# Four first weight parts split over two queues behind one activation tile, and the last sequence's own products moved by one head

## What was changed

The first block's weight parts 2 and 3 are no longer issued by ScalarE's queue behind parts 0 and 1; SyncE's queue issues them between tile 0 and tile 1 of `xt`. The own products of the last sequence are called after one of the remaining heads instead of two.

```diff
             sp.dma_start(xt[:, 0], t["xt"][0]).then_inc(xt_in[0], 16)
+            half, n = BLOCK_ORDER[0]
+            for k in range(KT // 2, KT):
+                sp.dma_start(w_raw[:, 0, k], t["wqkv"][half, n, :, k]).then_inc(w0_in[k], 16)
             for tile in range(1, 4):
                 sp.dma_start(xt[:, tile], t["xt"][tile]).then_inc(xt_in[tile], 16)
@@
             for j in range(ALL_PAIRS - OUT_LAG, ALL_PAIRS):
-                if j == ALL_PAIRS - OUT_LAG + 2:
+                if j == ALL_PAIRS - OUT_LAG + 1:
                     own_values(UNITS - 1)
                 output(j // PAIRS, j % PAIRS)
@@
             half, n = BLOCK_ORDER[0]
-            for k in range(KT):
+            for k in range(KT // 2):
                 act.dma_start(w_raw[:, 0, k], t["wqkv"][half, n, :, k]).then_inc(w0_in[k], 16)
```

## The computation

```python
q = jnp.einsum('bsd,ed->bse', x, Wq).reshape(bsz, seqlen, HQ, D)
k = jnp.einsum('bsd,ed->bse', x, Wk).reshape(bsz, seqlen, HK, D)
v = jnp.einsum('bsd,ed->bse', x, Wv).reshape(bsz, seqlen, HK, D)
q = _rope(_rmsnorm(q, q_norm_w), pos)
k = _rope(_rmsnorm(k, k_norm_w), pos)
k_all = jnp.concatenate([kc, k], axis=1)   # kc, vc: 512 cached keys and values
v_all = jnp.concatenate([vc, v], axis=1)
...
probs = jax.nn.softmax(scores, axis=-1)
o = jnp.einsum('bhqk,bkhd->bqhd', probs, v_all)
return jnp.einsum('bse,de->bsd', o.reshape(bsz, seqlen, HQ * D), Wo)
```

## The kernel as it stood

| what | value |
|---|---|
| median of 3 runs (lowest, highest) | 1438.11 us (1436.14, 1440.64) |
| profiled execution: time, span | 1437.2 us, 1435.3 us |
| TensorE busy / VectorE / ScalarE | 98% / 77% / 68% of the span |
| TensorE on the chain that ended last | 88% of the span |
| granted TensorE clock | 1.0 |
| `w_raw` parts of block 0: issue to landing, min / median / max | 4.6 / 7.4 / 10.4 us |
| cast of the four parts `w_hi` starts at | 5.58, 6.90, 9.04, 10.82 us |
| `ids` issued / first store of values issued | 7.52 us / 16.38 us |
| last `vown_lo` (low part of the last own values) | 1085.41 us, lasting 0.28 us |

### One profiled run, no edit

One profiled execution on the slowest core, in us unless ns is written; L12 is line 12 of the kernel. 1 busy time (PEld: TensorE's weight loads), 2 busy tenths in 40 slices (PEclk: granted clock), 3 DMA queues, 4 the chain that ended last, 5 costly groups with the idle time before them and its releaser, 6 DMA issues.

```text
span 1435.3 us, 29943 instructions
## 1 busy us (share of the span) xinstructions
PE 1413.3 (98%) x8726; PEld 1247.7 (87%) x8726; DVE 1110.8 (77%) x2418; ACT 974.3 (68%) x2275; POOL 562.4 (39%) x567
## 2 busy tenths in 40 slices
PE   9999999998899999999999999999999999999999
PEld 6888888877799999999988999999998888888886
DVE  6898898859999999999999999999993522214753
ACT  5677777759988888888898888888884322213420
POOL 1677777744444444444443444444440000000000
PEclk9999999999999999999999999999999999999999
DMA  7334344589677777777899999877756343331001
GB/s 263 105 111 143 112 126 144 153 274 280 187 200 210 211 209 211 212 213 209 219 301 241 230 229 231 225 207 211 214 166 139 85 122 103 83 141 51 0 1 59
DMA packets 269726, 245.15 MB, mean 171 GB/s; under 512 B 38210, under 2 KB 237138, under 8 KB 266130
## 3 DMA queue, kind: packets, MB, share of 16 engines
q1 hardware_dynamic: 236946, 145.55, 36.5%
q0 software_dynamic: 30912, 88.45, 21.9%
q10 hardware_dynamic: 1728, 9.44, 1.7%
HBM read 210.33 MB, written 27.26 MB: 166 GB/s over the span
## 4 chain that ended last, share of the span: by engine, by line
PE 88%; DVE 7%; issue 2%; ACT 2%; DMA 1%; SPq 0%; ACTq 0%; POOL 0%; DVEq 0%; POOLq 0%
PE o_ps L808 14%; PE pt_ps L788 7%; PE mm L743 5%; PE mm L747 5%; PE mm L744 5%; PE sc L777 4%; PE sc L779 4%; PE sc L778 4%; PE out_ps L828 4%; PE out_ps L830 4%; PE out_ps L829 4%; PE bank L907 3%; PE bank L903 3%; PE bank L899 3%; PE tn L759 2%
## 5 line engine op out<-in xcount | busy, mean ns | idle before, releaser
L1848 POOL DMA_INDIRECT vc<-in_vcache,vrow x256 | 267.2, 1044 | 382.4 <-PE o_ps L808 323.3
L808 PEld LDWEIGHTS o_ps<-pT,vc 128*128 128x128 f32 x2048 | 267.3, 191 | 22.9 <-ACT pT L1141 2.2
L808 PE MATMUL o_ps<-pT,vc 128*128 128x128 f32 x2048 | 270.5, 275 | 0.6 <-ACT pT L1141 0.6
L1105 ACT ACTIVATE probs<-probs,rows 128x544 f32<-128x544 f32 x256 | 192.0, 750 | 35.7 <-DVE rows L1409 35.7
L1409 DVE CUSTOM_DVE_ANT_0 probs<-sc,mask 128x544 f32<-128x544 f32 x256 | 184.7, 721 | 30.4 <-PE sc L779 29.0
L1141 ACT COPY pT<-pt_ps 128x512 f32<-128x512 f32 x256 | 149.7, 585 | 64.9 <-PE pt_ps L788 64.7
L1438 DVE TENSOR_TENSOR kl<-kc,k_hi 128x544 fp32r<-128x544 f32 x256 | 184.4, 720 | 3.7 <-ACT k_hi L1120 3.7
L777 PE MATMUL sc<-k_hi,q_lo 128*128 128x256 f32 (+1 forms) x512 | 168.2, 328 | 12.8 <-DVE kl L1438 12.4
L1120 ACT CAST k_hi<-kc 128x544 fp32r<-128x544 f32 x256 | 163.1, 637 | 0.0
L743 PE MATMUL mm<-w_hi,xt_lo 128*128 128x512 f32 x384 | 158.0, 412 | 1.6 <-ACT w_hi L1063 1.5
L1827 POOL TENSOR_TENSOR rstd<-var,halfs 128x4 f32<-128x4 f32 x80 | 117.0, 1462 | 97.6 <-DVE var L1368 97.6
(11 more groups left out here) (198 smaller groups left out, 3097.6 us busy)
## 6 DMA issues: line engine op xcount, KB each, us to landing
kc<-in_kcache SPq DMA_DIRECT2D x1024, 64.0 KB
q_d<-stage SPq DMA_DIRECT2D x64, 256.0 KB, 2.4
q<-q_d POOLq DMA_DIRECT2D x64, 256.0 KB
w_raw<-in_wqkv SPq DMA_DIRECT2D x11, 1024.0 KB, 6.0
wo_raw<-in_wo ACTq DMA_DIRECT2D x8, 1024.0 KB, 7.4
w_f<-in_w_gu SPq DMA_DIRECT2D x11, 512.0 KB, 3.8
b_gu<-in_b_gu SPq DMA_DIRECT2D x32, 172.0 KB, 6.0
a_gu_raw<-b_gu SPq DMA_DIRECT2D x10, 512.0 KB, 5.3
```

The lines of the kernel that those rows point to most:

```text
L808: last = nc.tensor.matmul(o_ps[:, u % 2, g * P:(g + 1) * P], vc[u % 2][:, c, D * g:D * g + D], pT[:, n % 2, c * P:(c + 1) * P], start=(g = ...
L1105: nc.scalar.activation(probs[:, n % 2, 0:KEYS], probs[:, n % 2, 0:KEYS], ACT.Exp, bias=minv[:, n % 2:n % 2 + 1], scale=-1.0, accum_out=psu ...
L1848: nc.gpsimd.indirect_dma_start(out=vc[u % 2][:, i, :], out_offset=None, in_=t["vcache"], in_offset=bass.IndirectOffsetOnAxis(ap=vrow[:, u, ...
```

## Measured

Run time stayed within half a per cent, down by 0.24%.

| | before | after |
|---|---|---|
| median, runs taken together | 1438.88 us (1436.14 to 1440.64, 10 runs) | 1434.99 us (1434.22 to 1437.37, 10 runs) |
| profiled execution: time, span | 1437.2 us, 1435.3 us | 1436.91 us, 1435.1 us |

The ratio is 0.9976, with a 95% interval of 0.9967 to 0.9986: 3.5 us less, between 2.0 and 4.7. The profiled execution of the changed kernel is one of the slower ones of its ten, so its span says little by itself; its rows are read one by one. A turned tile is a tile of queries or keys that TensorE transposes (`tn`).

A forecast was written before the change was run, and what follows sets the result against it. The prediction took TensorE to bound the kernel except for a few gaps, two of which the change acts on. It summed 1438.1 - 1.6 (start) - 0.6 (end of attention) = 1435.9 us, range 1433.6 to 1438.4 us.

The forecast's parts named there:

- Tile 1 sooner by about 2.7 us: Kernel start: all four weight parts there by about 7.5 us, three casts end near 8.8, tile 1 starts about 2.7 us sooner.
- the slower end that the forecast named: Start: tiles queue behind two weight parts, stores slip 1 to 2 us, about 1439.5 us; slower by over 0.3%: chance 0.05.
- Not all of it lasts, 1.6 us at the first turned tile: Start: the fifth pass's staging buffer waits for the first store, limiting the lasting gain; 1.6 us taken.
- The forecast's own cap: Fifth copy: first store lands at about 22.6 us, copy now starts at 24.03, so it can move about 1.4 us.
- 0.6 us at the end: End of attention: one head of about 0.68 us moves behind the own products, last operand ready about 1085.7 us; 0.6 us won.
- The sum, 2.2 us: Whole kernel: 1.6 us from the start and 0.6 us from the end, taking 1438.1 to 1435.9 us.
- TensorE is busy from there on, so it should reach the end.: After the own products at the end of attention: TensorE stays busy, so the 0.6 us won should reach the kernel's end.

The follow-up runs named there:

- change again, on another chip: Changed kernel with VectorE's low-part weight subtraction written one pass later, the same place in VectorE's order; 1433.61 us against 1436.55 for the kernel before, ratio 0.9980.

## Afterwards

### Why the prediction was right, and where it was short

**The main cause.** The gain comes from the third and fourth weight parts, which land earlier because only one tile of `xt` stands ahead of them on SyncE's queue. The last three casts follow each other from 6.65 us instead of ending with one at 10.82 us, tile 1 starts at 10.38 us instead of 12.81, and the first turned tile at 41.93 instead of 43.81 us. With this part alone the kernel took 1436.38 us against 1439.55, a ratio of 0.9981 (0.9973 to 0.9990); the whole change has 0.9976 (0.9967 to 0.9986).

**Tile 1 sooner by about 2.7 us.** The forecast had all four parts there by about 7.5 us and tile 1 of the first block cast right behind them. Measured 2.43 us. The parts did land in time, but tile 1 itself, now queued behind them, was waited for by 0.66 us and cast at 8.98 us. This was a small miss in the direction of the slower end that the forecast named, in which the tiles come late because they queue behind the weights. With the two parts behind four tiles instead of one, and still on the other queue, the third part was cast at 9.85 us and the fourth near 10.5 us, and the first turned tile came at 44.70 us, in a trace in which the granted clock had fallen as well. The time was 1438.89 us against 1439.55, a ratio of 0.9993 (0.9983 to 1.0002), with the end part still in: the split over two queues alone is worth little (0.3 us at the cast of the fourth part, and by the times at most about 2 us), and the order on the queue brings the gain.

The Trainium skill, "DMA: Bandwidth & Descriptors", section "Queues, rings and completion order", says that each DMA engine takes turns between the queues that have work for it, a packet at a time. The trace agrees as far as the shares go. From 5 to 7 us of the kernel before SyncE's queue (q1) and ScalarE's (q10) moved nearly the same number of bytes (packets, MB, share of 16 engines):

```profile
q1 hardware_dynamic: 208, 0.38, 51.0%
q10 hardware_dynamic: 207, 0.39, 50.4%
```

So the 1 MB of weights on ScalarE's queue had half of the transfer rate while the tiles on the other queue had the rest, and its last part landed at 10.79 us, 8.66 us after its issue. (The row of landing times in the table of the kernel before, 4.6 / 7.4 / 10.4 us, also counts the 1 MB load of the next block; the four parts alone took 4.6 / 6.5 / 8.7 us.) With half of the weights ahead of three of the tiles, and the same total, the last part landed by 7.6 us, where 7.5 us was forecast.

**Not all of it lasts, 1.6 us at the first turned tile.** The forecast was that the copy of the fifth pass would be held back by the first store. This cap was the right one and its size nearly so: the copy waits 1.65 us for the store and starts at 22.15 us, where 22.6 was forecast from the longest landing time, 6.2 us; this one took 5.8. It starts 1.88 us sooner than before, and the first turned tile does too. The forecast's own cap allowed 1.4 us; the 1.6 us that it took had no row behind the difference, and that it lies nearer to 1.88 is luck. When the 2 MB load of `y` was issued later, so that these 2 MB no longer stood ahead of the stores, the stores landed in 2.0 to 2.5 us instead of 4.4 to 6.1, the copy started at 21.65 us and the first turned tile at 41.44 us. The same edit on the kernel before gained nothing (ratio 1.0002, 0.9993 to 1.0012), as there the copy waits for TensorE.

**0.6 us at the end.** The forecast took the time from the last operand's end to the old start of the own products. Measured 0.43 us, in the whole change and with this part alone. The term was a little too large: the weight load of the own products starts about 0.1 us after the last operand is made (operand done at 1085.83 us, load at 1085.94), and their first matmul, whose load now starts 0.04 us ahead of it (0.22 us before), takes 0.47 us instead of 0.39. The weight loads stand still for 0.44 us there; for the matmuls it costs less, as two starts are 0.43 us apart where they are 0.23 us apart otherwise. The time of the kernel with this part alone, a ratio of 0.9993 (0.9985 to 1.0002), cannot show it.

**The sum, 2.2 us.** The forecast was 1435.9 us and the time 1434.99 us, although the 1438.1 us that the forecast started from, of three runs, lay 0.8 us below the median of ten. The traces give 1.88 + 0.43 = 2.3 us, and the times 3.5 us (2.0 to 4.7). The step that was left out is TensorE's clock, since the one trace of before showed 1.00 throughout. On three chips the kernel before has a mean granted clock of 1.000 in 37 of 71 executions and of 0.999 in 31, and the medians of those 31 are 1.33, 1.20 and 1.06 us above the median at 1.000 on the same chip. Three more have 0.998 and are only 0.0 to 0.4 us above it, so the mean clock does not give the cost of a single execution. In three other kernels whose last parts land as late, 15 of 32 executions have 0.999, and their medians are 0.4, 1.0 and 2.3 us above those at 1.000, from 4 to 8 executions each. In all 43 executions of the kernels with the earlier parts it is 1.000. Where a trace caught the fall, the clock was at 0.50 from about 11.2 to 14.3 us, after TensorE had been idle for 1.05 or 1.83 us ahead of the third part. With TensorE's gaps in the first 12 us of the kernel before filled by matmuls, and nothing else changed, 11 of 11 executions kept 1.000. Nearly half of some 1.2 us is 0.5 to 0.6 us on average, which makes 2.9 us of the 3.5; this is an estimate, as of the ten executions of the kernel before behind the 3.5 us only the traced one has its clock on record. The rest is within the interval and is not explained. Executions at 1.000 alone show the part without the clock: on one chip the changed kernel, written differently in one place but with the same order of work, took 1433.61 us (all 11 executions) against 1436.14 us (14 of the kernel before), 2.5 us less, where the traces give 2.3.

**"TensorE is busy from there on, so it should reach the end."** This holds for the average of many executions and not for one. In the two traces the lead shrank from 1.88 to 0.48 us over the projections. There VectorE's subtraction `w_lo` and GpSimd's product `rs` start within 10 to 30 ns of each other, and one of them takes long: in the changed kernel

```profile
74.47 0.68 DVE L1360 TENSOR_TENSOR w_lo<-w_raw,w_hi 128x512 fp32r<-128x512 f32 x1
...
77.51 1.27 DVE L1360 TENSOR_TENSOR w_lo<-w_raw,w_hi 128x512 fp32r<-128x512 f32 x1
```

against GpSimd at the same moments

```profile
74.45 1.30 POOL L1838 TENSOR_TENSOR rs<-tq,tab 128x256 f32<-128x256 f32 x1
...
77.49 0.74 POOL L1838 TENSOR_TENSOR rs<-tq,tab 128x256 f32<-128x256 f32 x1
```

In all 360 such pairs of the nine traces exactly one of the two is long, in 142 of them VectorE's. The pairs come in groups of four, one group to a block of weights. What a group costs shows in the turned tiles, which otherwise follow each other every 3.2 us: the 44 groups with no or one long subtraction cost 0.01 to 0.03 us, the 20 with three in a row 0.58 to 0.62 us, and the other 26 between 0 and 0.45 us. So when VectorE loses several times in a row, the rope chain is late and TensorE waits. Over the nine traces the stretch from the first to the last turned tile goes with the mean of the 40 subtractions:

| kernel | mean `w_lo`, ns | first to last turned tile, us |
|---|---|---|
| before, TensorE's gaps filled | 739 | 253.09 |
| change, `y` late | 781 | 253.09 |
| before, `y` late | 854 | 253.93 |
| before | 855 | 253.63 |
| two parts behind four tiles | 928 | 255.50 |
| end part alone | 942 | 255.34 |
| change | 971 | 255.03 |
| start part alone | 1058 | 256.68 |
| change again, on another chip | 1058 | 257.17 |

That is up to 4 us between traces which no part of the change asks for; the changed kernel alone has 255.03 and 257.17 us, in two executions with the same order of VectorE's work. An edit meant to take the two operations apart left VectorE's order, and so the pairs, as they were (71.17 and 71.15 us), so the link is a correlation with a visible mechanism and was not shown by taking it away. With one trace of nearly every kernel, whether an edit makes long subtractions more frequent is not shown either. The Trainium skill, "SBUF — State Buffer", section "Who interferes with whom", says that a VectorE instruction with two SBUF inputs contends with a GpSimd instruction that reads SBUF, that the ports they share are an exclusive lock, and that the order of issue decides who waits. The rows above agree with the first two: the loser's time is longer by 0.6 us, about what the winner takes. Which is first they do not show: GpSimd's record starts 10 to 30 ns ahead of VectorE's in all 360 pairs, whichever of the two wins.

### What to carry to other kernels

What counts for a first transfer is the number of bytes ahead of it, over all queues that are active: order them by first use, and look for the next thing that the queue holds back, here a store behind the load of `y`, which is issued at 7.9 us and first read at 424.9 us. A gap of TensorE near the start can cost more than its own length when the clock falls behind it (0.77 us at the first turned tile in one trace), and one trace may not show it: compare the mean clocks of all executions. When a change is worth 2 us of 1436, two landmarks in the traces, one just behind each edit, tell more than the spans, which here differed by 0.2 us.

### What was not expected of the hardware

- The granted clock fell to 0.50 (1.2 GHz) for about 3 us in a part of the executions of one and the same kernel, after idle times of TensorE of 1.05 us and 0.39 us in one trace and 1.83 us in another; in the trace of before, with 0.91 and 0.54 us, it stayed at 1.00. With TensorE's gaps there filled, it stayed up in 11 of 11 executions.
- Of two elementwise operations on VectorE and GpSimd whose records start within 30 ns of each other, exactly one takes about 0.6 us longer in all 360 pairs of nine traces (0.68 or 1.26 us, 0.73 or 1.30 us), and which one changes from pass to pass, although GpSimd's record always starts first.
